# Attentions run one after another, or as one pipeline of tiles with the normalisation and projections inside

## What was changed

`attend`, `normalize_and_project` and the two `l0_xattn`, `l1_attn` bodies give way to one function, `chain`, that takes a list of attentions. It numbers their tiles through (16 for layer 0, 24 for layer 1, 8 for each of the others) and runs all of them in one phase. The queries, keys and values of a tile are made two steps ahead of its scores, the turned input three steps, the statistics five steps; the normalisation behind the attention (`post`) is treated as further tiles. The products for the queries lie in the bank of the mixed values, those for the keys, the values and the turned tiles in one other bank, and waits keep writers and readers of a bank apart in each step. The square root on ScalarE becomes a first guess by an integer operation on VectorE and three Newton steps on GpSimd, for two tiles at a time; GpSimd also applies the normalisation. The table of layer 0's relative bias and four other transfers are issued at the start of the chain.

```diff
+class Attention:
+    wo: object
+    dst: object
+    norm: object = None
+    weights: object = None
+    memory: object = None
+    query: object = None
+    key_bias: object = None
+    value_bias: object = None
+    bias: object = None
+    row: object = None
+    fresh: bool = False
...
+        def chain(layers, post=None, load=None, beside=None):
+            n = TILES * len(layers)
+            layer = lambda v: layers[v // TILES]
+            last = layers[-1]
+            normal = [v for v in range(n) if layer(v).norm is not None]
+            if post is not None:
+                normal += list(range(n, n + TILES))
+            made = [v for v in range(n) if layer(v).weights is not None]
+            rowed = [v for v in range(n) if layer(v).row is not None]
+            paired = [v for v in normal if v % 2 == 1]
+            upto = lambda group, v: sum(x <= v for x in group)
+            tile_cols = lambda t: slice(t * P, (t + 1) * P)
+            FIRST, END = -5, n + 6
...
+                def steps(*order):
+
+                    for step in range(FIRST, END):
+                        for stage, lag, group in order:
+                            if step - lag in group:
                                 stage(step - lag)
+
+                every = range(n)
...
+                    c = Chain(pool, s["refined"])
+
+                    def mask_keys(v):
...
+                    def normalize_inputs(v):
+                        k = upto(normal, v)
+                        pool.wait_ge(s["guessed"], k // 2)
+                        pair = slice(v % TILES - 1, v % TILES + 1)
+                        y, x, z = rstd[:, pair], NV[:, pair], NV[:, TILES:TILES + 2]
+                        for i in range(3):
+                            for ins in (lambda: pool.tensor_tensor(z, y, y, ALU.mult), lambda: pool.tensor_tensor(z, z, x, ALU.mult),
+                                        lambda: pool.tensor_scalar(z, z, 1.5, None, ALU.add),
+                                        lambda: pool.tensor_tensor(y, y, z, ALU.mult)):
+                                c.step(ins())
+                        for u in (v - 1, v):
+                            t = u % TILES
+                            x = layer(u).norm[0] if u < n else post[0]
+                            if u - TILES in normal:
+                                pool.wait_ge(s["xturned"], upto(normal, u - TILES))
+                            pool.tensor_scalar(XN[:, t, :], x[:, t, :], mv[:, t, 0:1], rstd[:, t:t + 1],
+                                               ALU.subtract, ALU.mult).then_inc(s["xn"], 1)
+
+                    steps((mask_keys, -1, every), (add_row, 0, rowed), (normalize_inputs, -5, paired))
...
+                    def seventh_bank_is_read(step):
+                        for name, group, v in (("ocopied", every, step - 3), ("htout", normal, step + 2),
+                                               ("kout", made, step + 1)):
+                            if upto(group, v):
+                                pe.wait_ge(s[name], upto(group, v))
+                        if upto(made, step + 1):
+                            pe.wait_ge(s["vout"], 2 * upto(made, step + 1))
...
+                    def turn_input(v):
+                        pe.wait_ge(s["xn"], upto(normal, v))
+                        seventh_bank_is_read(v - 3)
+                        pe.transpose(x_of, XN[:, v % TILES, :], ident).then_inc(s["xturned"], 1)
+
+                    def make_keys_and_values(v):
+                        a, t = layer(v), v % TILES
+                        if v >= TILES and t == 0:
+                            pe.wait_ge(rest_loaded, REST)
+                        seventh_bank_is_read(v - 2)
+                        pe.wait_ge(s["htout"], upto(normal, v))
+                        pe.matmul(k_of, a.weights[1], a.memory[:, tile_cols(t)], start=True, stop=True)
+                        wv = a.weights[2].rearrange("p (j r e) -> p r j e", j=8, r=2)
+                        for b in range(PER):
+                            for r in range(2):
+                                mm = pe.matmul(v_of[r * SEQ:(r + 1) * SEQ, b * SEQ:(b + 1) * SEQ].rearrange("p (j e) -> p j e", j=8),
+                                               a.memory[:, t * P + b * SEQ:t * P + (b + 1) * SEQ], wv[:, r],
+                                               start=True, stop=True)
+                        mm.then_inc(s["kvmade"], 1)
...
+                    def sixth_bank_is_read(step):
+                        for name, group, v in (("added", every, step - 3), ("normed", every, step - 2), ("qout", made, step + 1)):
+                            if upto(group, v):
+                                pe.wait_ge(s[name], upto(group, v))
...
+                    def make_queries(v):
+                        sixth_bank_is_read(v - 2)
+                        pe.wait_ge(s["htout"], upto(normal, v))
+                        pe.matmul(q_of, layer(v).weights[0], HT[:, tile_cols(v % TILES)], start=True, stop=True)\
+                          .then_inc(s["qmade"], 1)
...
+                    steps((scores, 0, every), (turn_out, 2, every), (turn_input, -3, normal), (make_keys_and_values, -2, made),
+                          (turn_probs, 1, every), (project_out, 2, every), (make_queries, -2, made), (mix, 1, every))
...
+                    def average_input(v):
+                        t = v % TILES
+                        x = layer(v).norm[0] if v < n else post[0]
+                        if v >= TILES:
+                            dve.wait_ge(s["added"], v - TILES + 1)
+                        c.step(dve.bn_stats(stats[:, t, :], x[:, t, :]))
+                        if t % 2 == 0:
+                            if v - TILES in normal:
+                                dve.wait_ge(s["xn"], upto(normal, v - TILES + 1))
+                            c.step(dve.bn_aggr(mv[:, t, :], stats[:, t, :]))
+                            return
+                        c.step(dve.bn_aggr(mv[:, t, :], stats[:, t, :]))
+                        eps = layer(v).norm[1] if v < n else post[1]
+                        x, y = NV[:, t - 1:t + 1], rstd[:, t - 1:t + 1]
+                        c.step(dve.tensor_scalar(x, mv[:, t - 1:t + 1, 1], eps, None, ALU.add))
+                        c.step(dve.tensor_scalar(y.bitcast(INT), x.bitcast(INT), -0.5, float(0x5f3759df), ALU.mult, ALU.add))
+                        dve.tensor_scalar(x, x, -0.5, None, ALU.mult).then_inc(s["guessed"], 1)
...
+                    def add(v):
+                        a, t = layer(v), v % TILES
+                        if a.row is not None:
+                            dve.wait_ge(s["based"], upto(rowed, v))
+                        dve.wait_ge(s["projected"], v + 1)
+                        sixth_bank_is_written(v + 2)
+                        dve.tensor_tensor(a.dst[:, t, :], a.dst[:, t, :], out_of, ALU.add).then_inc(s["added"], 1)
...
+                    def keep_queries(v):
+                        t = v % TILES
+                        if v >= TILES and t == 0:
+                            dve.wait_ge(rest_loaded, REST)
+                        bias, factor = layer(v).query
+                        sixth_bank_is_written(v - 2)
+                        dve.tensor_scalar(QT[:, tile_cols(t)], q_of, 0.0 if bias is None else bias, factor,
+                                          ALU.add, ALU.mult).then_inc(s["qout"], 1)
...
+                    steps((shift, 0, every), (average_input, -5, normal), (normalize_mix, 1, every), (add, 2, every),
+                          (keep_queries, -2, made))
...
+                    def seventh_bank_is_written(step):
+                        for name, group, v in (("oturned", every, step - 2), ("xturned", normal, step + 3),
+                                               ("kvmade", made, step + 2)):
+                            if upto(group, v):
+                                act.wait_ge(s[name], upto(group, v))
+
...
+                    steps((copy_out, 2, every), (copy_probs, 1, every), (copy_input, -3, normal), (keep_keys, -2, made),
+                          (exponent, 0, every), (keep_values, -2, made))
...
             normalize(X, XR, HT, 1e-5)
             normalize(XR, XN, HT, 1e-5, w("c_ln1_g"), w("c_ln1_b"))
             token_qk(w("L1f_q"), w("L1f_k"), w("L1f_v"), False, HD ** -0.5)
-            attend(w("L1f_o"), XR, "causal")
-            normalize(XR, XN, HT, 1e-5, w("c_ln2_g"), w("c_ln2_b"), counted=True)
+            chain([Attention(w("L1f_o"), XR, bias="causal")], (XR, 1e-5, w("c_ln2_g"), w("c_ln2_b")))
...
         def l1_xattn(counted):
-            with phase("zeroed") as (block, s):
-                @block.gpsimd
-                def _(pool):
-                    pool.memset(XR[:, :, :], 0.0).then_inc(s["zeroed"], 1)
-            normalize_and_project((QT, w("L1xs_q"), HT, w("c_L1xs_bq"), HD ** -0.5),
-                                  (KT, w("L1xs_k"), CT, w("c_L1xs_bk"), 1.0), (CT, w("L1xs_v")), counted)
```

(194 more changed lines are left out.)

139 lines of the change are left out of this document (57 added, 82 removed).

## The program it belongs to

```python
def _layernorm(x, axis=-1, eps=1e-05):
    m = jnp.mean(x, axis=axis, keepdims=True)
    v = jnp.var(x, axis=axis, keepdims=True)
    return (x - m) / jnp.sqrt(v + eps)
...
x = x + _L0_attn_ref(_layernorm(x, axis=-1), ...)
x = x + _L0_xattn_ref(ctx_1024, _layernorm(x, axis=-1), ctx_1024, ...)
x = x + _L0_ffn_ref(_layernorm(x, axis=-1), ...)
x = x + _L1_attn_ref(_layernorm(x, axis=-1), ...)
x = x + _L1_xattn_ref(_layernorm(x, axis=-1), ctx_1024, mask_Bx1x1xS2_ff0, ...)
...
def _L3_xattn_ref(q, k, v, Wq, bq, Wk, bk, Wv, bv, Wo, bo):   # 16 heads of 8; the other attentions are like it
    qh = (q @ Wq.T + bq).reshape(B, S, H, Hd).transpose(0, 2, 1, 3)
    kh = (k @ Wk.T + bk).reshape(B, S, H, Hd).transpose(0, 2, 1, 3)
    vh = (v @ Wv.T + bv).reshape(B, S, H, Hd).transpose(0, 2, 1, 3)
    scores = jnp.einsum('bhqd,bhkd->bhqk', qh, kh) / jnp.sqrt(jnp.float32(Hd))
    attn = jax.nn.softmax(scores, axis=-1)
    out = jnp.einsum('bhqk,bhkd->bhqd', attn, vh)
    out = out.transpose(0, 2, 1, 3).reshape(B, S, D)
    return out @ Wo.T + bo
```

## The kernel as it stood

| what | value |
|---|---|
| time, median of 3 runs | 1582.87 us (1581.71 to 1586.98) |
| profiled execution, its time | 1587.7 us |
| profiled execution, its span | 1585.8 us |
| busy: TensorE, VectorE, ScalarE, GpSimd | 71%, 51%, 35%, 18% of the span |
| layer 0, from the first key spread of its first attention to the end of the normalisation behind its second | 64.2 to 171.0 us |
| layer 1, three attentions, from the aggregation of the statistics to the last statistics | 315.4 to 504.6 us |
| feed-forward part of layer 1, first maximum of its attention to the end of the normalisation behind it | 703.7 to 747.7 us |
| layer 2, aggregation to the end of the normalisation behind the attention | 868.5 to 921.6 us |
| layer 3, the same | 1467.0 to 1518.7 us |

### Its profile

How to read it: one execution, slowest core, us unless ns; L and a number is a source line. 1 busy time by engine, 2 the same in 40 slices (tenths; PEclk the granted TensorE clock), 3 DMA queues, 4 the chain that set the end, 5 groups by cost and what they waited for, 6 DMA issues and landing times. The chain is left out here.

```text
span 1585.8 us, 31819 instructions
## 1 busy us (share of the span) xinstructions
PE 1126.9 (71%) x13217; PEld 794.2 (50%) x13217; DVE 803.2 (51%) x2069; ACT 553.1 (35%) x946; POOL 282.4 (18%) x268
## 2 busy tenths in 40 slices
PE   3378599887978776667175836927888898886852
PEld 2255444355655444456164623915666676774521
DVE  4565333445545544336224755435656555563757
ACT  2244332234334222335032511215444434443541
POOL 0202000021120000020430203514322333320200
PEclk8597699968578899868585857957999999998975
DMA  4002276300000000000410023230000000000000
GB/s 190 1 27 103 63 189 192 93 1 1 1 1 2 2 2 2 0 1 21 154 53 1 2 90 113 62 102 2 2 2 2 2 2 2 2 2 0 2 1 13
DMA packets 31263, 59.75 MB, mean 38 GB/s; under 512 B 4456, under 2 KB 19432, under 8 KB 30768
## 3 DMA queue, kind: packets, MB, share of 16 engines
q1 hardware_dynamic: 25872, 46.52, 10.0%
q10 hardware_dynamic: 2688, 6.70, 1.1%
q0 software_dynamic: 2560, 4.49, 0.9%
HBM read 52.42 MB, written 9.77 MB: 39 GB/s over the span
## 5 line engine op out<-in xcount | busy, mean ns | idle before, releaser
L580 POOL TENSOR_TENSOR BIG<-KT,CS 128x512 f32<-128x512 f32 x64 | 64.4, 1036 | 548.7 <-SPq L166 424.0
L668 DVE TENSOR_REDUCE BIG<-PS 128x16 f32<-128x1024 f32 x64 | 78.3, 1224 | 102.3 <-PE PS L618 101.0
L714 ACT ACTIVATE BIG<-BIG 128x1024 f32<-128x1024 f32 x64 | 67.6, 1056 | 71.1 <-DVE BIG L669 70.4
L642 PE MATMUL PS<-VD,BIG 128*64 128x18 f32 x2048 | 82.3, 225 | 8.4 <-ACT BIG L708 8.0
L642 PEld LDWEIGHTS PS<-VD,BIG 128*64 128x64 f32 x2048 | 77.1, 156 | 20.5 <-issue 17.6
L629 PE MATMUL PS<-CS,BIG 128*128 128x128 f32 x512 | 84.1, 319 | 0.0
L708 ACT ACTIVATE BIG<-PS 128x512 f32<-128x512 f32 x128 | 71.4, 595 | 36.5 <-PE PS L629 35.1
L1419 DVE TENSOR_TENSOR BIG<-BIG 128x1024 f32<-128x1024 f32 x32 | 39.2, 1225 | 83.3 <-ACT BIG L1411 83.3
L669 DVE TENSOR_TENSOR BIG<-PS,BIG 128x1024 f32<-128x1024 f32 x64 | 78.3, 1224 | 2.2
L618 PE MATMUL PS<-BIG,QT 32*64 32x256 f32 x1024 | 57.5, 508 | 25.1 <-POOL BIG L580 16.9
L629 PEld LDWEIGHTS PS<-CS,BIG 128*128 128x128 f32 x512 | 71.7, 167 | 6.9 <-issue 3.8
(11 more groups left out here) (428 smaller groups left out, 2533.2 us busy)
## 6 DMA issues: line engine op xcount, KB each, us to landing
BIG<-gates_dram SPq DMA_DIRECT2D x64, 256.0 KB, 4.2
BIG<-L2f_w_dram SPq DMA_DIRECT2D x48, 128.0 KB, 3.3
WT<-weights_dram ACTq DMA_DIRECT2D x1, 4685.5 KB
BIG<-L0f_w_dram SPq DMA_DIRECT2D x16, 256.0 KB, 3.3
BIG<-L1f_w_dram SPq DMA_DIRECT2D x16, 256.0 KB, 5.6
BIG<-L3a_w_dram SPq DMA_DIRECT2D x1, 2048.0 KB, 7.9
xs_dram<-slots_dram SPq DMA_DIRECT2D x1, 1300.0 KB, 13.4
EXTRA<-xs_dram SPq DMA_DIRECT2D x15, 81.2 KB, 2.1
```

The costliest lines, as they stand in the source:

```text
L580: pool.tensor_tensor(KM[t], KT[:, t * P:(t + 1) * P].unsqueeze(1).broadcast_to([P, GROUPS, P]), cst("gmask").unsqueeze(2).broadcast_to([P, ...
L642: mm = pe.matmul(mixed[q, 2 * j:2 * j + 2, :], PT[t % 2][:, j, q], VD[:, PER * t + b, j, :, :], start=True, stop=True)
L668: c.step(dve.tensor_reduce(m, S, AX.X, ALU.max))
L714: act.activation(EX[t % 3], EX[t % 3], ACT.Exp).then_inc(s["exped"], 1)
```

## Forecast, written ahead of the run

Warm tiles were taken as bound by TensorE and the score banks. Layer 1 saves 44 us, layer 0 18, layer 1's feed-forward attention 2, layers 2 and 3 cost 10: 54 less, 1529 us, range 1503 to 1556.

## Measured

The kernel now needs 4.3% more time.

The changed kernel takes 1652.43 us (median of 4 runs, 1650.38 to 1654.02) against 1584.92 us for the kernel before on the same chips; the ratio is 1.043, 95% interval 1.040 to 1.045. The profiled execution has a span of 1648.2 us.

What follows compares the result with a forecast made beforehand.

Steps and rivals of the forecast that it cites:

- the price of a tile with projections: Time per tile inside the attentions: 5.1 us with projections made inside, 4.2 us without.
- Filling and draining: Start and end of the joined stretches: layer 1 filling 9, draining 6 us; layer 0 cold start 5, drain with last normalisation 10.
- A shorter front and tail: Gain at the start and end of the single attentions, set against about 1 us more a tile; no separate size given.
- the three single attentions: Attentions in layer 1's feed-forward part, layer 2 and layer 3: 2 us less, 5 more and 5 more.
- Joining attentions removes boundaries: One boundary goes in layer 0 and two in layer 1, with the refilling and cold clock behind them.
- The other terms of the sum: Stage changes: layer 1 44 us less, layer 0 18 less, single attentions 2 less, 5 more and 5 more.
- The way to the other side: TensorE stays at the lower clock, tiles take about 8.5 us, kernel 1623 us; chance of slower 0.06.

## Afterwards

### Why the prediction was wrong

The prediction was 1529 us, 54 less than before; the kernel took 1652.43 us, 4.3% more than before.

**The main cause of the slowdown** is that the square root of the normalisation, moved from ScalarE to three Newton steps on GpSimd, became a chain of twelve dependent operations (3.45 us) that ends ahead of a product which TensorE takes in order. TensorE idled 119.0 us in 37 recorded waits for the normalised tile; the phases that went had cost it 20.2 us of such waits (64.3 before, 44.1 left). With one Newton step in place of three, and nothing else changed, the kernel took 0.982 of the time before in place of 1.043: 6.1 points, or about 96 us of 1585. With no Newton steps and the application on VectorE it was 0.961 (1514.63 us).

**The clock multiplied it.** With one step instead of three, TensorE's waits for the tile fell by 67 us (119.0 less 51.6); the rest of the 96 is not idle time put down to that wait. In a long tile, products behind the wait took 1.83 us more, with the granted clock at 0.52 after an idle time of 2.86 us. Over the long tiles of layer 0's second attention the clock was 0.82, 0.61 and 0.81, over the short ones 1.00, 1.00 and 0.89. Four products whose results nobody uses, put into every second tile where TensorE waits, made the changed kernel faster (ratio 1.023 in place of 1.043, about 32 us). The page TensorE: Matmul & The Clock Gate of the Trainium skill, section HAM oscillation, describes a loop in which TensorE waits in every turn, is throttled again each time, and begins the next turn at the lower clock; the rows here agree, with 0.52 behind the wait and 1.00 in the tile before it.

**The step that failed** is the price of a tile with projections, 5.1 us for all of them. The text named the Newton operations and said that they might stall the turned input, and then put no time on it. Tiles without a new normalisation met the price: 4.73 us in the third attention of layer 1, 0.65 more than before (4.08), where 0.8 to 1.0 was estimated. Tiles with it did not: seven spacings of maxima took 49.2 us in the second attention of layer 0 (7.0 each, short tiles of 4.1 to 5.4 and long ones of 8.9 to 11.5 in turn) and 47.3 us in layer 3 (6.8 each, 3.6 before).

**What the price should have held.** In the trace after, the statistics of a pair close once VectorE is through with the subtraction, about 3.5 us into a tile; twelve dependent operations and an application follow, and the next tile turns that input almost at once. Only what fits into the rest of a tile of 4.8 us is hidden: in the tile shown, the normalised input came 4.4 us after the last of the statistics (113.85 to 118.23 us), TensorE was ready for it after 1.5, and the other 2.86 us are its wait. No row of before had a small dependent GpSimd operation, and the prediction put no bound on one.

**Filling and draining** were too low as well. In layer 1 it was 15.4 us from the first statistics to the first maximum, with 9 forecast, and the chains of two pairs lie in it; behind the last maximum, where no normalisation follows there, it was 8.6 us with 6 forecast. Where one follows, nothing covers its last chains: from the last maximum to the end of the stage it was 23.1 us in layer 0, with 10 forecast, and 23.2 us in layer 3, with 13.5 before. A shorter front and tail had been put down as a gain for the three single attentions, with 2 less, 5 more and 5 more in all; they took 15.1, 30.6 and 33.0 us more. Of layer 3's 33.0, 22.1 lie between the first maximum and the last, 9.7 behind them and 1.2 ahead.

**What was right.** Joining attentions removes boundaries. In layer 1 the two stretches from the last maximum of one attention to the first of the next were 27.5 and 25.4 us before and 9.1 and 4.7 after, 39.1 less in all; it gained 22.7 us (44 forecast), as the tiles took much of that back (the first attention took 51.5 us from its first maximum to its last, 33.3 before). Its second attention went from the lower clock (0.50) to 0.81 between these, and yet took 45.2 us where it had taken 44.2: projections and waits used up what the clock gave. The other terms of the sum held to within 8 us a stage: in the run with no Newton steps and the application on VectorE, layer 0 took 21.2 us less, layer 1 51.8 less, the three single attentions 1.6 less, 2.6 more and 3.1 more, where 18 and 44 less and 2 less, 5 more and 5 more were forecast. That run took 0.961 of the time before, 62 us less on 1580, close to the forecast 54, though it leaves the Newton steps out and so does not carry the cost of a full root. With the normalisation put back as phases, and the projections and the two last attentions of layer 1 kept in one pipeline, the kernel took 0.985 of the time before; there the second attention of layer 1 ran at a granted clock of 0.87 and took 34.4 us from its first maximum to its last, 44.2 before.

**The way to the other side** that the prediction named, TensorE at its lower clock throughout (1623 us), was not it: the clock fell behind waits, in every second tile where inputs are normalised, and the waits came first.

What stays open: how the complete root on VectorE, or ScalarE with its tables, would do inside the tiles, and whether the same chain could be given more time, with the statistics taken earlier or the input turned later. Neither was tried.

### What to carry to other kernels

Before work moves to an otherwise idle engine, multiply the number of dependent operations by their spacing from start to start and set that against the slack at the point where an in-order engine consumes the result; that the engine has free time says nothing. A wait that recurs in every second tile costs TensorE twice, once as idle time and once at the lower clock behind it, so a few microseconds of chain can outweigh a removed phase. At the front and the end of a pipeline nothing covers such a chain. What pays is the boundary that joining removes: with the normalisation put back as phases, layer 1 with its two last attentions joined took 41.9 us less than before, 20.7 of it at the boundary that went, while layers 2 and 3, with eight tiles each, nothing to join and the projections moved inside, took 6.8 and 5.5 us more.

### What the runs showed of the hardware

GpSimd's operations on 128x2 values start 0.29 us apart when each waits for the one before; VectorE's three in a row at the end of the statistics (L737 to L739) start 0.20 to 0.21 us apart.

An application of the normalisation to a 128x128 tile takes 0.80 us on GpSimd (median of 64) and 0.34 us on VectorE (median of 32 before). The GPSIMD Engine Reference of the Trainium skill, section Engine selection, compares GpSimd with VectorE for elementwise work and has "1-input is roughly line-rate"; the measurement differs, at 2.4 times VectorE's time.

In the run in which VectorE applied the normalisation, two applications took 1.42 us when they met the spreading of the keys on GpSimd, and a single one up to 1.21 us (median 0.35). The timeline of VectorE and GpSimd there:

```profile
109.15 1.04 POOL L549 TENSOR_TENSOR BIG<-KT,CS 128x512 f32<-128x512 f32 x1 [3.50 <-ACT KT L806]
109.26 1.42 DVE L725 TENSOR_SCALAR XNR<-X,mv,rstd 128x128 f32<-128x128 f32 x2
```

The pair on VectorE ends 0.5 us after GpSimd's operation does (110.19), as if the first had stood still until then. The Trainium skill's page SBUF — State Buffer, section Who interferes with whom, says that such an operation of VectorE and one of GpSimd can want the same pair of ports and that the later one waits for the whole of the other; this row agrees, and no run here isolates it.
